# Gated linear attention between two quantized products: mean of squares in four column tiles, roots given back in four row tiles

### What does this kernel compute?

```python
x = x + 0.5 * _L0_ffn_ref(_layernorm(x), L0_ffn_rhs)      # int8 rows and columns, dequantized
# attention on _layernorm(x):
q = (x @ Wq); k = (x @ Wk); v = (x @ Wv)                   # heads: 32, 32, 64 channels
gk = jax.nn.log_sigmoid(x @ Wgk1 @ Wgk2 + bgk2) / 16.0
# per token: h = h * exp(gk)[..., None] + k[..., None] * v[..., None, :];  o = (q * scale) . h
g = x @ Wg
o = o * jax.lax.rsqrt(jnp.mean(o * o, axis=-1, keepdims=True) + 1e-5) * gnw   # mean over a head's 64 channels
o = o * (g * jax.nn.sigmoid(g))
x = x + o.reshape(Bx, Tx, 1024) @ Wo
x = x + 0.5 * _L0_ffn_ref(_layernorm(x), L0_ffn_rhs)
```

### What does the change do?

The mean is taken by four products of 256 columns, each with a 32-column matrix `MEAN` in a column tile of its own, so that the four quarters of the columns lie on four partition groups of one bank with two useful rows each. The root is then taken on 128 x 256 in place of 128 x 1,024. A new product, `pe_rb`, gives the roots back to 64 partitions per head: four products of 256 columns in four row tiles with a matrix `BACK`, each into one of banks 4 to 7. ScalarE copies these to `R0`. `pe_rb` stands 16 instructions behind the mean in the last gate product, 8 into the second value product of the next round, and 10 behind the mean in the first output product, which now holds the mean of the last tile after its first half. In the last round ScalarE's roots and copies stand before the variance root of the first output tile. `pe_u`, `pe_z`, `pe_a` and `pe_wo` wait for the copies where they waited for the logarithms or, in `pe_u` of tile 0, for `v_am`.

```diff
     def pe_u(e, n, il):
         if n > NP:
-            if il == 0:
-                e.wait_ge(*at("v_am", n - 1, 1))
-            else:
-                e.wait_ge(*at("a_ms", n - 1, 0, 1))
+            e.wait_ge(*at("a_rb", n - 1, 0, il))
...
     def pe_ms(e, r, il):
-        for pr in range(2):
-            e.wait_ge(*at("a_sq", r, il, pr))
-            ins = e.matmul(bank(6 + pr), ONESB[:, :], R0[:, pr * 512:(pr + 1) * 512], start=True, stop=True)
-            done(ins, "t_ms", r, il, pr)
+        for g in range(4):
+            if g % 2 == 0:
+                e.wait_ge(*at("a_sq", r, il, g // 2))
+            ins = e.matmul(bank(6)[g * 32:(g + 1) * 32, 0:256], MEAN[:, :], R0[:, g * 256:(g + 1) * 256],
+                           start=True, stop=True, tile_position=(0, g * 32))
+        done(ins, "t_ms", r, il)
+
+    def pe_rb(e, r, il):
+        e.wait_ge(*at("a_rs", r, il))
+        if il == 1 and r + 1 < NR:
+            e.wait_ge(*at("v_h", r, 1))
+        for g in range(4):
+            rows = slice(g * 32, (g + 1) * 32)
+            ins = e.matmul(bank(4 + g)[:, 0:256], BACK[rows, :], ZS[rows, :],
+                           start=True, stop=True, tile_position=(g * 32, 0))
+        done(ins, "t_rb", r, il)
...
-            pe_v(e, r, 0, 1)
+            pe_v(e, r, 0, 1, between=((8, lambda: pe_rb(e, r - 1, 1)),) if r > NP else ())
...
-            pe_g(e, r, 3, between=lambda: pe_ms(e, r, 0))
+            pe_g(e, r, 3, between=((24, lambda: pe_ms(e, r, 0)), (40, lambda: pe_rb(e, r, 0))))
...
-        pe_wo(e, 0)
-        pe_ms(e, NR - 1, 1)
+        pe_wo(e, 0, between=((24, lambda: pe_ms(e, NR - 1, 1)), (34, lambda: pe_rb(e, NR - 1, 1))))
...
+        e.drain()
+        for c in range(2):
+            e.memset(MEAN[c * 64:(c + 1) * 64, c:c + 1], 1.0 / DV)
+            for i in range(4):
+                rows = slice(i * 32, (i + 1) * 32)
+                e.tensor_copy(BACK[rows, c * 64:(c + 1) * 64],
+                              IDF[rows, i * 32 + c:i * 32 + c + 1].broadcast_to([32, 64]))
...
     def dve_or(e, r, il):
         for pr in range(2):
-            e.wait_ge(*at("a_rs", r, il, pr))
+            e.wait_ge(*at("a_rb", r, il, pr))
...
     def act_rs(e, r, il):
+        e.wait_ge(*at("t_ms", r, il))
+        e.activation(ZS[:, :], bank(6)[:, 0:256], AF.Ln, bias=EPS)
+        e.drain()
+        done(e.activation(ZS[:, :], ZS[:, :], AF.Exp, scale=-0.5), "a_rs", r, il)
+
+    def act_rb(e, r, il):
+        e.wait_ge(*at("t_rb", r, il))
         for pr in range(2):
-            e.wait_ge(*at("t_ms", r, il, pr))
-            rs = R0[:, pr * 512:(pr + 1) * 512]
-            done(e.activation(rs, bank(6 + pr), AF.Ln, bias=EPS), "a_ms", r, il, pr)
-        e.drain()
-        for pr in range(2):
-            rs = R0[:, pr * 512:(pr + 1) * 512]
-            done(e.activation(rs, rs, AF.Exp, scale=-0.5), "a_rs", r, il, pr)
+            done(e.copy(R0[:, pr * 512:(pr + 1) * 512].rearrange("p (b x) -> p b x", x=256),
+                        PS[2 + pr][:, :].rearrange("p (b x) -> p b x", x=512)[:, :, 0:256]), "a_rb", r, il, pr)
...
             act_v(e, r, 0, 0)
             if r > NP:
                 act_rs(e, r - 1, 1)
+                act_rb(e, r - 1, 1)
...
             act_sq(e, r, 0)
             act_rs(e, r, 0)
+            act_rb(e, r, 0)
             act_g(e, r, 3)
...
+        act_rs(e, NR - 1, 1)
+        act_rb(e, NR - 1, 1)
         act_istdb(e, 0)
-        act_rs(e, NR - 1, 1)
         act_uqb(e, 0)
```

More of the change, by code:

```diff
@@ L79, in build_program @@
     MASK = sb("MASK", 128, BF16)
-    ONESB = sb("ONESB", 128)
+    MEAN = sb("MEAN", 32)
+    BACK = sb("BACK", 128)
     PAR = sb("PAR", 2)
@@ L155, in build_program @@
     signal("g_hbd", [(NP - 1, 1)] + main[:-1])
-    for nm in ("a_sq", "t_ms", "a_ms", "a_rs", "v_or", "v_of"):
+    for nm in ("a_sq", "a_rb", "v_or", "v_of"):
         signal(nm, halves(main))
+    for nm in ("t_ms", "a_rs", "t_rb"):
+        signal(nm, main)
     for nm in ("t_g", "a_g", "v_gc", "a_sg"):
@@ L316, in pe_u, with pe_v @@
         done(ins, "t_u", n, il)
-    def pe_v(e, r, il, h):
+    def pe_v(e, r, il, h, between=()):
         if h == 0:
@@ L330, in pe_v @@
                 n += 1
+                for k, other in between:
+                    if k == n:
+                        other()
         done(ins, "t_v", r, il, h)
@@ L334, in pe_z @@
         e.wait_ge(*at("v_ul", r, 1))
+        if r > NP:
+            e.wait_ge(*at("a_rb", r - 1, 1, 0))
         if r == 0:
@@ L370, in pe_qk, with pe_g @@
         done(ins, "t_" + nm, r, u)
-    def pe_g(e, r, u, between=None):
+    def pe_g(e, r, u, between=()):
         pr = u // 2
@@ L385, in pe_g @@
                     n += 1
-            if m == 0 and between is not None:
-                between()
+                    for k, other in between:
+                        if k == 24 * m + n:
+                            other()
         done(ins, "t_g", r, u)
@@ L425, in pe_a @@
             if r > NP:
-                e.wait_ge(*at("a_ms", r - 1, 1, 1))
+                e.wait_ge(*at("a_rb", r - 1, 1, 1))
         for mc in range(4):
@@ L467, in pe_ms, with pe_wo @@
             e.wait_ge(*at("v_ul", r + 1, 1))
-        for pr in range(2):
-            e.wait_ge(*at("a_sq", r, il, pr))
-            ins = e.matmul(bank(6 + pr), ONESB[:, :], R0[:, pr * 512:(pr + 1) * 512], start=True, stop=True)
-            done(ins, "t_ms", r, il, pr)
-    def pe_wo(e, t):
+        for g in range(4):
[13 more added lines that the diff above has]
+        done(ins, "t_rb", r, il)
+    def pe_wo(e, t, between=()):
         e.wait_ge(d_bo[t % 4], 16 * (t // 4 + 1))
@@ L480, in pe_wo @@
             else:
-                e.wait_ge(*(at("v_x3", t - 2, h) if t > 2 else at("a_ms", NR - 1, 1, h)))
+                e.wait_ge(*(at("v_x3", t - 2, h) if t > 2 else at("a_rb", NR - 1, 1, 1)))
                 ps = bank(6 + h)
@@ L489, in pe_wo @@
                     n += 1
+                    for k, other in between:
+                        if k == 24 * h + n:
+                            other()
             done(ins, "t_wo", t, h)
@@ L570, in dve_setup @@
                 e.memset(PAR[i * 32:(i + 1) * 32, c:c + 1], 1.0 if i % 2 == c else 0.0)
-        for i in range(2):
-            for c in range(2):
-                e.memset(ONESB[i * 64:(i + 1) * 64, c * 64:(c + 1) * 64], 1.0 / DV if i == c else 0.0)
+        e.memset(MEAN[:, :], 0.0)
         e.wait_ge(*at("g_const"))
```

### What does the profiler show before the change?

One profiled execution on the slowest core, in us unless ns is written; L12 is line 12 of the kernel. 1 busy time (PEld: TensorE's weight loads), 2 busy tenths in 40 slices (PEclk: granted clock), 3 DMA queues, 4 the chain that ended last, 5 costly groups with the idle time before them and its releaser, 6 DMA issues.

```text
span 1174.8 us, 21593 instructions; the slowest of 8 cores (1166.1 to 1174.8 us)
## 1 busy us (share of the span) xinstructions
PE 1099.4 (94%) x8468; PEld 715.3 (61%) x8468; DVE 680.8 (58%) x1095; ACT 323.8 (28%) x558; POOL 153.5 (13%) x158
## 2 busy tenths in 40 slices
PE   4569798999999999999999999999999999999996
PEld 3236354647857857857857857857858734444442
DVE  6685858464374374374374375375342456666665
ACT  2513131330451451451451451451451410000000
POOL 1388876200000000000000000000000000000000
PEclk9689898999999999999999999999999999999998
DMA  8434433122012012012012022011006213444342
GB/s 283 123 81 118 142 126 108 55 64 64 19 46 64 20 46 63 20 46 64 20 45 64 20 46 64 19 46 46 2 37 198 91 63 96 130 146 139 126 108 89
DMA packets 58595, 92.42 MB, mean 79 GB/s; under 512 B 36608, under 2 KB 36608, under 8 KB 58496
## 3 DMA queue, kind: packets, MB, share of 16 engines
q1 hardware_dynamic: 37088, 71.12, 18.9%
q0 software_dynamic: 4224, 14.68, 4.0%
q10 hardware_dynamic: 17184, 5.25, 2.4%
HBM read 53.81 MB, written 29.36 MB: 71 GB/s over the span
## 4 chain that ended last, share of the span: by engine, by line
PE 88%; DVE 5%; DVEq 2%; ACT 2%; issue 1%; DMA 1%; ACTq 0%
PE PS L328 19%; PE PS L367 16%; PE PS L488 14%; PE PS L383 14%; PE PS L299 6%; PE PS L497 5%; PE PS L450 2%; PE PS L470 2%; PE PS L351 2%; PE PS L314 2%; PE PS L431 1%; PE PS L458 1%; DMA XS<-x 1%; DVE BC L692 1%; DVE XS L664 1%
## 5 line engine op out<-in xcount | busy, mean ns | idle before, releaser
L488 PE MATMUL PS<-WV,WQ 128*128 128x512 bf16 x768 | 169.9, 382 | 2.8 <-ACT R L964 2.8
L328 PE MATMUL PS<-WV,UTH 128*128 128x512 bf16 x704 | 162.9, 385 | 1.4 <-DVE UTL L679 1.1
L488 PEld LDWEIGHTS PS<-WV,WQ 128*128 128x128 bf16 x768 | 75.4, 98 | 95.1 <-issue 5.9
L383 PE MATMUL PS<-UTH,WG 128*128 128x256 bf16 x1024 | 128.9, 273 | 0.0
L328 PEld LDWEIGHTS PS<-WV,UTH 128*128 128x128 bf16 x704 | 68.1, 99 | 87.2 <-issue 13.2
L383 PEld LDWEIGHTS PS<-UTH,WG 128*128 128x128 bf16 x1024 | 98.8, 98 | 17.6 <-issue 4.6
L1145 POOL TENSOR_SCALAR HBD<-HS,PAR 128x256 f32<-128x256 f32 x32 | 17.9, 572 | 692.7 <-PE PS L458 549.1
L367 PE MATMUL PS<-UTH,WK 128*128 128x256 bf16 x704 | 87.5, 273 | 0.0
L328 PE MATMUL PS<-WV,UTL 128*128 128x512 bf16 x352 | 83.2, 379 | 0.0
L299 PE MATMUL PS<-WF,UQT 128*128 128x512 bf16 x320 | 74.0, 385 | 3.4 <-ACT UQT L895 3.4
L367 PEld LDWEIGHTS PS<-UTH,WK 128*128 128x128 bf16 x704 | 68.8, 98 | 11.5
(11 more groups left out here) (167 smaller groups left out, 1641.0 us busy)
## 6 DMA issues: line engine op xcount, KB each, us to landing
XS<-x SPq DMA_DIRECT2D x20, 512.0 KB, 4.0
x2s<-XS SPq DMA_DIRECT2D x16, 512.0 KB, 2.6
os<-OFS SPq DMA_DIRECT2D x16, 512.0 KB, 2.8
WQ<-os SPq DMA_DIRECT2D x16, 512.0 KB, 5.1
WK<-x2s SPq DMA_DIRECT2D x16, 512.0 KB, 3.5
y<-WK SPq DMA_DIRECT2D x16, 512.0 KB, 2.6
WG<-wf SPq DMA_DIRECT2D x8, 512.0 KB, 12.6
WQ<-wv SPq DMA_DIRECT2D x4, 512.0 KB, 18.9
```

The costliest lines, as they stand in the source:

```text
L328: ins = e.matmul(ps, x[:, dt * 256 + il * 128:dt * 256 + (il + 1) * 128], WV[:, c:c + 512], start=(n == 0), stop=(n == 23))
L383: ins = e.matmul(ps[:, m * 256:(m + 1) * 256], WG[:, c:c + 128], x[:, dt * 256:(dt + 1) * 256], start=(n == 0), stop=(n == 23))
L488: ins = e.matmul(ps, OT[t % 4][:, b:b + 128], WV[:, c:c + 512], start=(n == 0), stop=(n == 23))
```

### What were the times without the change?

| | us |
|---|---|
| median of 3 runs (lowest to highest) | 1177.93 (1176.37 to 1178.46) |
| the profiled execution's own time | 1176.73 |
| its span in the profile, slowest core (core 5) | 1174.8 |
| spans of the eight cores | 1166.1 to 1174.8 |
| TensorE busy in that span | 1099.4 (94%) |
| VectorE busy | 680.8 (58%) |
| ScalarE busy | 323.8 (28%) |
| the two float32 products of the mean (line 470), first to last | 316.9 to 946.1 |

### What was expected?

It took TensorE, running back to back, to bound the main rounds; 3.5 us from second tiles, 2.4 from first tiles and 3.5 at the end summed to 9 us less: 1169 us, range 1163.5 to 1174.5.

### Faster or slower?

Change in run time: -0.71%.

| | before | after |
|---|---|---|
| median of the first comparison, us | 1177.06 | 1169.59 |
| ratio, 95% interval | | 0.9929 (0.9907 to 0.9951) |
| median of the second, on another chip, us | 1176.22 | 1169.89 |
| ratio, 95% interval | | 0.9950 (0.9936 to 0.9963) |
| the traced execution's own time, us | 1176.73 | 1165.65 |

The kernel is faster by 0.5 to 0.7%, 6 to 8 us. In some executions, most of them on the chip of the first four experiments, two or four cores ran at a lower granted clock (about 0.955 where the others had 0.98) and took some 20 us longer, which widens two of the intervals there; the times and stretches given with the experiments are of executions and cores without that.

What follows compares the result with a forecast made beforehand.

Steps and rivals of the forecast that it cites:

- Rounds: Main rounds: shorter TensorE work per mean saves 3.5 us over seven second tiles and 2.4 us over seven first tiles.
- the price of 1.2 us for the two short bursts: TensorE, each mean: about 0.55 us for the mean and 0.65 us for the roots given back, replacing 1.96 and 1.88 us.
- the mean of a second tile: Main rounds: each mean of a second tile saves about 0.5 us, seven of them 3.5 us.
- that of a first tile: Main rounds: each first tile's mean saves 0.35 us after a wait for copies, 2.4 us over seven rounds.
- The copies: ScalarE's copies, about 0.6 us each, come later and hold the next round's first transposes about 0.2 us.
- The last round: First tile's mean in the last round: without transposes in between, it saves nothing.
- The end: Last mean, moved into the first output product: about 6.3 us become 2.8, saving 3.5 us.
- the slow clock behind the old wait: Second output product, after 2.77 us of waiting: some 1.7 us of slow clock, which the change hides.
- The new wait for squares: Middle of the first output product, about 939.4 us: the last mean stands before its squares and waits 1.5 us.
- The rival: Late copies hold transposes, second output product and next round, 1.4 us by 8; slow clock; about 1181 us; slower 0.06.

Runs made afterwards that it cites:

- the first four experiments: Four runs: only the last mean moved, only the rounds changed, the mean on the whole array, only the setup added; beside them the kernel before took 1176.1 to 1179.5 us.

### Why was the prediction right in its total, and where its terms were off?

The forecast was 9 us less, 1169 us; measured were 1169.6 and 1169.9, which is 7.5 and 6.3 us below the medians before. The agreement in the total is in part luck: the forecast started from 1177.9 us, and in the two comparisons the kernel before took 1177.1 and 1176.2. The cause of the gain is what was forecast: TensorE, which sets the pace of the main rounds, spends less on the mean of squares, because four column tiles run at once, and no longer waits at the last mean. With the mean put back on the whole array, in the same number of instructions, the rounds took 634.8 us where they take 618.6 in tiles, and 621.9 before the change. The gain is smaller than the sum that was made for it, though: 3.3 us in the rounds, 2.4 at their end and 0.6 (between overlapping medians) behind, 6.3 together.

- **Rounds, forecast 5.9 us, measured 3.3.** The step that failed is the price of 1.2 us for the two short bursts that replace each mean, the mean in column tiles and the product that gives the roots back in row tiles. Their own length was right, 0.57 to 0.68 us for the mean and 0.65 for the roots given back. What was left out is what the large products beside them lose: about 0.09 us at each entry into a tiled burst (except in front of the mean of tile 0, where both kernels wait), and a little behind the bursts in the gate product. A mean with its roots costs 1.4 to 1.5 us in place of 1.72 to 1.79. So the mean of a second tile saved 0.29 us, not 0.5 (seven of them 2.0 us in place of 3.5), and that of a first tile 0.28, not 0.35 (seven of them 2.0 in place of 2.4); from the 4.0 us go 0.4 in the last round, below, and 0.3 for a wait in the sixth round, 0.47 us in place of 0.15, in front of the mean of tile 0. The trace before could have given the price: there the eight gate products in front of the attention's bursts in column tiles take 0.97 us, and 0.87 elsewhere. The Trainium skill, "TensorEngine Tiling (Array Packing)", Tiling Modes, says that changing the tiling mode drains TensorE. The traces agree: the mean on the whole array has no such loss in front of it (1.73 us for the eight products before it, 1.82 in front of the mean in column tiles).
- **The copies, forecast to hold the next transposes 0.2 us per round, do not.** The transposes start 0.92 us after the last eight products, which take 0.87 in an undisturbed stream. So for the first tile two errors nearly cancelled, the bursts priced too low and a wait that did not come.
- **The last round, forecast to save nothing, lost 0.4 us.** Its next attention output product waits 0.67 us for VectorE, which multiplies with copies that now come later than the roots did.
- **The end, forecast 3.5 us, measured 2.4, and 0.6 behind it.** Moving the last mean into the middle of the first output product was right: with the old mean in the new place alone this stretch fell by 2.0 us. Too large was the slow clock behind the old wait, 1.7 us, which was taken from the one core that the profile showed. In that execution the other seven cores had the same wait and kept the clock: they took 35.5 to 35.7 us there, the profiled one 37.4. On a core like that one the end did gain 4 us, but the kernel's time could not: core 6, which kept its clock, had a span of 1173.2 us beside its 1174.8. The new wait for squares was smaller than forecast, some 0.8 us in place of 1.5. The forecast put the new place at 939.4 us; half of the 48 products that start at 934.82 and take 10.53 us end at about 940.1.
- **What made the total fit, and was not forecast.** In both traced executions of the changed kernel the cores reached the first attention output product some 2 us earlier than before, 304.5 and 304.8 us against 307.0 on average, in a stage that the change hardly touches. Building the two new matrices alone left it at 307.5 us. Within one execution this arrival spreads over 5 to 8 us between cores, so it may be chance, and the forecast had not counted on it. It goes with the granted clock between 60 and 300 us, 0.954 and 0.955 on average where it was 0.949 before; why the clock was higher is not shown. With it the slowest core gained 5.9 us in one comparison and 8.4 by the ratio of the other.

The rival, that late copies hold up transposes, the second output product and the next round, did not come about: no wait for the copies is over 0.1 us, except the 0.67 us in the last round, which is for VectorE's product with them.

### What carries over to other kernels?

A small float32 product that fills only a few useful rows of its output is worth packing into four column tiles: the burst shrank to a third. Price the neighbours with it, though, since every entry into tiles between large products took about 0.09 us here, and splitting one burst into two pays it twice; where a kernel already has a tiled burst, its trace shows that price beforehand. A loss that one core shows, such as a clock that falls after a wait, should be looked up on all cores before it goes into a sum; and the same move of a dependent product into the middle of independent work may be worth nearly as much as the faster product (2.0 us here, beside 3.3).

### What did the runs show of the hardware that was not expected?

- Eight float32 instructions of 256 columns take 1.73 us on the whole array and 0.57 in four column tiles, 3.0 times less. The Trainium skill, "TensorEngine Tiling (Array Packing)", Theoretical Speedup, gives up to four times as a maximum; the loss at the entry makes it 1.73 to 0.66, 2.6 times.
- Entering a burst in column or row tiles from a stream of whole-array products cost 0.09 us (eight 512-column products took 1.82 to 1.83 us in place of 1.73); a float32 burst on the whole array in the same place cost nothing extra (1.73).
- After the same wait of 2.8 to 3.2 us behind the last mean, the granted clock fell from 2.4 to 1.2 GHz on one core of eight in the traced execution before, on one in the run that changed only the rounds and on three in the run that only added the two matrices; the other 19 cores kept the clock. Each fall cost 1.5 to 1.7 us, as the difference of 37.4 to 35.7 us.
